# Pairs of one score and one maximum in the TensorE order of a causal attention kernel

### Which function is being tuned?

```python
q = q * cos + _rotate_every_two(q) * sin
k = k * cos + _rotate_every_two(k) * sin
scores = jnp.einsum('bhqd,bhkd->bhqk', q, k) * scale
scores = scores + mask[None, None]          # -inf where kpos > qpos
attn = jax.nn.softmax(scores.astype(jnp.float32), axis=-1).astype(q.dtype)
out = jnp.einsum('bhqk,bhkd->bhqd', attn, v)
```

### What does the change do?

A pair on TensorE may now be two scores, two maxima, or one of each; the plan counts scores and maxima singly. Where a pair holds one of each, they lie in opposite halves of the array, since maxima are now made with the upper half first. The maxima may run ahead of the scores by 160 single pieces, or to the end of the next task, where they could run four tasks ahead. The weights of the plan have other values, and there are two more of them. Masks of the diagonal are issued for both members of a pair, half by half. The cost constants that the plan works with keep their values. The plan no longer sorts the chosen banks by number. What each matmul, reduction and exponential computes stays the same.

```diff
-LEAD = 4
+LEAD = 160
...
     def take(n):
-        banks = sorted(sorted(free, key=lambda b: (free[b], b))[:n])
+        banks = sorted(free, key=lambda b: (free[b], b))[:n]
         return banks, max(free[b] for b in banks)
...
-            if main in rows and s - PROBS < val:
-                banks, ready = take(2)
-                begins = begin_at(max(ready, rows[main]), "pair")
-                choices.append((act - begins + PACE * max(begins - pe, 0), "score", begins, banks))
...
-            if n <= main + LEAD and not (turn and late_nm is not None) and (n < QRING or n - QRING in main_end):
...
-                choices.append((dve - begins + MOST_BIAS + PACE * max(begins - pe, 0), "most", begins, banks))
+        if main in rows and s - PROBS < val:
+            s_ready = rows[main]
+            after_s = (score + 1) // JH
+            if after_s == s or after_s < len(STEPS) and STEPS[after_s][0] == main and after_s - PROBS < val:
+                begins = begin_at(max(both_free, s_ready), "pair")
+                choices.append((act - begins + PACE * max(begins - pe, 0), "scores", begins, two))
+        if n is not None and (n <= main + 1 or most - score <= LEAD) and not (turn and late_nm is not None) \
+                and (n < QRING or n - QRING in main_end):
+            m_ready = main_end[n - QRING] + LOAD_NS if n >= QRING else 0.0
+            after_m = (most + 1) // RTILES
+            if after_m == i or after_m < len(UNITS) and UNITS[after_m][0] == n:
+                begins = begin_at(max(both_free, m_ready), "pair")
+                choices.append((dve - begins + MOST_BIAS + PACE * max(begins - pe, 0), "maxima", begins, two))
+        if s_ready is not None and m_ready is not None:
+            begins = begin_at(max(both_free, s_ready, m_ready), "pair")
+            choices.append((BOTH_ACT * act + (1 - BOTH_ACT) * dve - begins + BOTH_BIAS + PACE * max(begins - pe, 0),
+                            "both", begins, two))
...
+        if kind in ("scores", "maxima", "both"):
+            parts = {"scores": "ss", "maxima": "mm", "both": "sm"}[kind]
...
+                streams, masks = max(streams, w), max(masks, mask)
+            pe_order.append(("pair", work, after))
...
-PACE = 5.69
-MOST_BIAS, SMALL_BIAS = -233.34, 1204.49
-VALUES_BIAS, VALUES_STEP, VALUES_AGAIN = 1557.84, 14.18, 1579.51
+PACE = 9.83
+MOST_BIAS, SMALL_BIAS = -576.1, 1084.0
+BOTH_ACT, BOTH_BIAS = 0.16, -586.5
+VALUES_BIAS, VALUES_STEP, VALUES_AGAIN = 2742.3, 329.2, 1804.9
...
+            def pair(work, after):
...
+                banks_read(after)
+                for kind, at, place, to in work:
+                    if kind == "score":
+                        score(at, place, to)
+                    else:
+                        most(at, place, to)
+                for half in range(RTILES):
+                    for kind, at, place, to in work:
+                        if kind == "score" and step_diag(at):
+                            score_mask(at, place, to, half)
+                        elif kind == "most" and unit_diag(at):
+                            most_mask(at, place, to, half)
...
             def most(i, r, from_bank):
                 n, t, kc, b = UNITS[i]
-                dve.wait_ge(most_done, RTILES * i + r + 1)
+                dve.wait_ge(most_done, RTILES * i + RTILES - r)
```

More of the change, by code:

```diff
@@ L112, in plan @@
     late_nm = turn = norm = None
-    at, pair, val = 0, 0, 0
-    pairs = JP * len(STEPS)
+    most, score, val = 0, 0, 0
     def take(n):
-        banks = sorted(sorted(free, key=lambda b: (free[b], b))[:n])
+        banks = sorted(free, key=lambda b: (free[b], b))[:n]
         return banks, max(free[b] for b in banks)
@@ L147, in maxima_of @@
         turn = (dve + CUT_NS, n)
-    while pair < pairs or val < len(STEPS) or at < len(UNITS) or turn or norm:
+    while score < JH * len(STEPS) or val < len(STEPS) or most < RTILES * len(UNITS) or turn or norm:
         choices = []
-        main = STEPS[pair // JP][0] if pair < pairs else len(TASKS)
-        if pair < pairs:
-            s = pair // JP
-            if main in rows and s - PROBS < val:
-                banks, ready = take(2)
-                begins = begin_at(max(ready, rows[main]), "pair")
-                choices.append((act - begins + PACE * max(begins - pe, 0), "score", begins, banks))
-        if at < len(UNITS):
-            n = UNITS[at][0]
-            if n <= main + LEAD and not (turn and late_nm is not None) and (n < QRING or n - QRING in main_end):
-                banks, ready = take(2)
-                begins = begin_at(max(ready, main_end[n - QRING] + LOAD_NS if n >= QRING else 0.0), "pair")
-                choices.append((dve - begins + MOST_BIAS + PACE * max(begins - pe, 0), "most", begins, banks))
+        main = STEPS[score // JH][0] if score < JH * len(STEPS) else len(TASKS)
+        two, both_free = take(2)
+        one, one_free = take(1)
+        s, i = score // JH, most // RTILES
+        n = UNITS[i][0] if i < len(UNITS) else None
+        s_ready = m_ready = None
+        if main in rows and s - PROBS < val:
[15 more added lines that the diff above has]
+                            "both", begins, two))
@@ L164, in plan @@
         for kind, small in (("turn", turn), ("norm", norm)):
             if small:
[L166 to L169, removed]
+                begins = begin_at(max(one_free, small[0]), "turn")
+                choices.append((SMALL_BIAS + PACE * max(begins - pe, 0), kind, begins, one))
@@ L170, in plan @@
+        if val < s and not (norm and LAST[STEPS[val][0]] == val):
             begins = begin_at(max(exp_end[val], pv_free if STEPS[val][1] == 0 else 0.0), "values")
-            choices.append((VALUES_BIAS - VALUES_STEP * (pair // JP - val) + (VALUES_AGAIN if mode == "values" else 0)
+            choices.append((VALUES_BIAS - VALUES_STEP * (s - val) + (VALUES_AGAIN if mode == "values" else 0)
                             + PACE * max(begins - pe, 0), "values", begins, None))
@@ L174, in plan @@
         after = read_by(banks) if banks else None
[L175 to L206, removed]
-                else:
-                    late_nm = n
-            at, pe, mode = at + 1, begins + max(w * PE_COLUMN + PE_FIXED, PE_LEAST) + masks, "pair"
@@ new lines, in plan @@
+        if kind in ("scores", "maxima", "both"):
+            parts = {"scores": "ss", "maxima": "mm", "both": "sm"}[kind]
+            work, streams, masks = [], 0.0, 0.0
+            for part, bank in zip(parts, banks):
+                if part == "s":
+                    s, j = divmod(score, JH)
+                    w, mask = step_width(s), MASK_S_NS if step_diag(s) else 0
+                    ready = begins + w * PE_COLUMN + mask + PE_TO_ACT
+                    if j == 0 and s >= PROBS:
+                        ready = max(ready, pv_end[s - PROBS] + PE_TO_ACT)
+                    on_act(("exp", s, j, bank), ready, w * ACT_COLUMN + ACT_FIXED, bank)
+                    exp_end[s] = act + ACT_TO_PE + (SELECT_NS if step_diag(s) else 0)
+                    work.append(("score", s, j, bank))
+                    score += 1
+                    if j == JH - 1 and LAST[main] == s:
+                        main_end[main] = act
+                        if main + QRING < len(TASKS):
+                            sp_order.append((act, "queries", main + QRING))
+                        if s in LAST_OF_QUAD:
+                            g = LAST_OF_QUAD.index(s)
+                            for k in range(CHUNKS * g + KRING, min(CHUNKS * (g + 1) + KRING, CHUNKS * QUADS)):
+                                sp_order.append((act, "keys", k))
+                else:
+                    i, r = divmod(most, RTILES)
+                    w, mask = unit_width(i), MASK_M_NS if unit_diag(i) else 0
+                    on_dve(("most", i, RTILES - 1 - r, bank), begins + w * PE_COLUMN + mask + PE_TO_DVE,
+                           w * DVE_COLUMN + DVE_FIXED, bank)
+                    work.append(("most", i, RTILES - 1 - r, bank))
+                    most += 1
+                    if late_nm is not None:
+                        maxima_of(late_nm)
+                        late_nm = None
+                    if most == RTILES * (LAST_UNIT[n] + 1):
+                        if n == 0 or n == len(TASKS) - 1:
+                            maxima_of(n)
+                        else:
+                            late_nm = n
+                streams, masks = max(streams, w), max(masks, mask)
+            pe_order.append(("pair", work, after))
+            pe, mode = begins + max(streams * PE_COLUMN + PE_FIXED, PE_LEAST) + masks, "pair"
@@ L210, in plan @@
         elif kind == "turn":
-            pe_order.append(("turn", turn[1], None, banks, after))
-            pe, mode = begins + TURN_NS, "turn"
-            on_act(("turn", turn[1], None, banks[0]), pe + PE_TO_ACT, CW * ACT_COLUMN + ACT_FIXED, banks[0])
+            pe_order.append(("turn", (turn[1], banks[0]), after))
```

(85 more changed lines are left out.)

### Where does the old version spend its time?

How to read it: one execution, slowest core, us unless ns; L and a number is a source line. 1 busy time by engine, 2 the same in 40 slices (tenths; PEclk the granted TensorE clock), 3 DMA queues, 4 the chain that set the end, 5 groups by cost and what they waited for, 6 DMA issues and landing times. The chain is left out here.

```text
span 2006.1 us, 37062 instructions
## 1 busy us (share of the span) xinstructions
PE 1882.1 (94%) x13224; PEld 954.3 (48%) x13224; DVE 1652.2 (82%) x2905; ACT 1375.9 (69%) x2739; POOL 243.4 (12%) x219
## 2 busy tenths in 40 slices
PE   7838999999999999999999999999999998979998
PEld 4525443443545444353544444444434334658886
DVE  5967999999899999999799999979999901548886
ACT  3423666668687777878777777777887896666553
POOL 4720000000000000000000000000000000854442
PEclk9976999989899999999999999999999998989999
DMA  5862100000103000000300000010000003212330
GB/s 175 228 182 70 30 17 15 18 18 1 27 20 89 10 10 9 9 11 2 80 18 10 9 9 3 11 33 10 1 2 2 1 2 131 85 50 95 105 105 32
DMA packets 58715, 87.10 MB, mean 43 GB/s; under 512 B 9428, under 2 KB 31444, under 8 KB 58552
## 3 DMA queue, kind: packets, MB, share of 16 engines
q1 hardware_dynamic: 58552, 84.89, 14.6%
HBM read 58.19 MB, written 20.97 MB: 39 GB/s over the span
## 5 line engine op out<-in xcount | busy, mean ns | idle before, releaser
L941 DVE TENSOR_REDUCE mx<-banks 128x1 f32<-128x512 f32 (+3 forms) x2304 | 1310.4, 637 | 132.7 <-PE banks L847 101.3
L911 ACT ACTIVATE prob<-banks 128x512 f32<-128x512 f32 (+3 forms) x2304 | 1114.7, 609 | 323.1 <-PE banks L823 244.9
L884 PE MATMUL banks<-prob,v_all 128*17 128x512 f32 (+3 forms) x4608 | 578.4, 575 | 0.0
L847 PE MATMUL banks<-k_aug,q_aug 48*128 48x512 f32 (+3 forms) x2304 | 517.9, 444 | 52.5 <-POOL later_h L979 29.6
L823 PE MATMUL banks<-q_aug,k_aug 52*128 52x512 f32 (+3 forms) x2304 | 523.9, 453 | 15.8 <-DMA q_aug<-small_rows 12.1
L823 PEld LDWEIGHTS banks<-q_aug,k_aug 52*128 52x128 f32 x2304 | 228.9, 189 | 410.4 <-ACT prob L911 294.5
L847 PEld LDWEIGHTS banks<-k_aug,q_aug 48*128 48x128 f32 x2304 | 232.9, 191 | 304.7 <-ACT prob L911 199.9
L988 POOL CAST nm_p<-nm 128x16 fp32r<-128x16 f32 x32 | 6.8, 211 | 1437.5 <-DVE nm L947 1437.5
L884 PEld LDWEIGHTS banks<-prob,v_all 128*17 128x17 f32 x4608 | 76.8, 95 | 157.2 <-ACT prob L911 86.3
L855 PEld LDWEIGHTS banks<-id_h,later_h 64*128 64x128 f32 x1024 | 99.5, 204 | 3.1
L855 PE MATMUL banks<-id_h,later_h 64*128 64x128 f32 x1024 | 97.1, 266 | 0.0
(11 more groups left out here) (117 smaller groups left out, 1435.1 us busy)
## 6 DMA issues: line engine op xcount, KB each, us to landing
parts_scratch<-p SPq DMA_DIRECT2D x64, 256.0 KB, 4.2
w_s<-in_w SPq DMA_DIRECT2D x16, 1024.0 KB, 5.6
xs<-in_x SPq DMA_DIRECT2D x16, 512.0 KB, 4.6
q_aug<-parts_scratch SPq DMA_DIRECT2D x64, 128.0 KB, 2.5
k_aug<-parts_scratch SPq DMA_DIRECT2D x64, 128.0 KB
cs<-in_rope SPq DMA_DIRECT2D x8, 512.0 KB, 5.9
q_aug<-parts_scratch SPq DMA_DIRECT2D x64, 64.0 KB, 2.5
k_aug<-parts_scratch SPq DMA_DIRECT2D x64, 64.0 KB
```

The costliest lines, as they stand in the source:

```text
L847: mm = nc.tensor.matmul(bank(banks[r])[:, 0:width], q_aug[rows, n % QRING, b, t * P:(t + 1) * P], k_aug[rows, b, key_slot(n, kc)[0], 0:wid ...
L884: mm = nc.tensor.matmul(pv[32 * j:32 * j + VW, q0:CW], v_all[:, g, kb, j, :], prob[:, s % PROBS, j, q0:CW], start=(kb == 0), stop=(s == LA ...
L911: nc.scalar.activation(prob[:, s % PROBS, j, q0:CW], bank(from_bank)[:, q0:CW], ACT.Exp, scale=float(HD) ** -0.5).then_inc(act_read, 1)
L941: nc.vector.tensor_reduce(mx[:, n % QRING, r, b, t, kc:kc + 1], bank(from_bank)[:, 0:unit_width(i)], AX_X, ALU.max).then_inc(dve_read, 1)
```

### How long did it take before?

| | before |
|---|---|
| time, median of 3 (lowest to highest) | 2004.99 us (2001.13 to 2005.98) |
| the profiled execution: its time, its span | 2008.02 us, 2006.1 us |
| PE busy, share of the span | 1882.1 us, 94% |
| DVE (VectorE) busy | 1652.2 us, 82% |
| ACT (ScalarE) busy | 1375.9 us, 69% |
| maxima on DVE (line 941) | 2304 instructions, 1310.4 us busy, 132.7 us idle just before them |
| exponentials on ACT (line 911) | 2304 instructions, 1114.7 us busy, 323.1 us idle just before them |
| granted TensorE clock, mean of the span | 0.958 |

### What happened to the run time?

Change in run time: -2.2%.

The changed kernel takes 1958.24 us (median of 4, 1956.77 to 1960.61), beside 2005.49 us for the kernel before (2001.13 to 2008.83). The ratio is 0.9779, with a 95% interval of 0.9764 to 0.9793: 2.2% faster.

The account below looks back on a forecast made before the run. The prediction took the order in which engines delay each other to set the pace, with VectorE having least slack. Two fifths of its 125 us idle time, 50 us, off 2005 us gave 1955 us, between 1915 and 2004 us.

Parts of the forecast that it names:

- the reader with the least slack: Mid attention: VectorE, busy 186.53 and 177.85 us in two stretches of 200 us, against ScalarE's 154.45 and 155.40.
- a stand of TensorE on ScalarE's banks: Attention: TensorE waiting for ScalarE to empty a bank, 234.0 us in 370 waits; mixing should less often leave VectorE empty.
- two fifths: Attention: the share of VectorE's idle time expected to come back, 50 us.
- 125 us: Seven stretches of attention: VectorE's idle time, about 9%, the most to be had in the body.
- The way to slower: Some 2000 pairs each taking 0.06 us longer, 120 us, ending near 2030 us; chance of slower by over 0.3%: 0.13.
- slack of 95 us: TensorE's room, about 95 us, between the starts of two pairs and the pace of VectorE.
- 0.33 us: Distance between the starts of two pairs on TensorE, set beside 0.61 us that a bank's maximum costs VectorE.
- the last 60 us: End of attention: about 60 us that do not shrink, with ScalarE alone busy, 47.86 of 50 us.

Follow-up runs that it names:

- control: Changed kernel with the mixed choice taken out and the lead rule and six weights of before put back, leaving only the bookkeeping: 2016.02 us, ratio 1.0078 to the kernel before.

### Why was the prediction right?

The predicted 1955 us was 3 us off. The engine that limits and the way in which the change helps were right. The size given to mixing was too large, a gain of the lead was left out, and the two errors cancelled.

- **What bounds attention.** I had said that VectorE is the reader with the least slack and that its idle time is all there is to win. That holds: before and after, its idle time before maxima fell by 55.2 us and the span by 48.6 us. Over eight kernels, with spans from 1957.5 to 2021.9 us, the span less this idle time stays between 1873 and 1891 us. ScalarE's idle time does not go with the time in this way: the kernel without the mixed choice has more of it than the kernel before, 337.5 us for 323.1 us, and a span that is 17.6 us shorter.
- **The main cause.** VectorE is starved less, and the largest part of that comes from issuing one score and one maximum together where the plan finds it fitting. With the mixed choice alone taken out, the changed kernel took 1990.95 us, not 1958.24 us. With the weights then chosen anew for pairs of one kind it took 1994.43 us. TensorE's granted clock, as a mean over an execution, differs between kernels and moves the time; at an equal 0.963 the spans are 1989.4 us for this refitted kernel and 1955.0 to 1958.8 us for the changed one. With the old weights and the old lead, at 0.956, mixing took the span from 2010.6 us to 1983.4 and 1985.1 us. So mixing is worth 26 to 33 us.
- **How it works.** I expected that a stand of TensorE on ScalarE's banks would empty VectorE less often. That is what happened: from 200 to 1500 us TensorE's loads ahead of scores and maxima stand for ScalarE nearly as long, 396 us after and 416 us before, but VectorE waits for new maxima 103 times and not 208 times. Before, two long stands made 21.3 us of these waits and 206 short ones the other 79.3 us. After, all 103 are short and come to 52.7 us. Without mixing, but with the new lead, they are 205 short ones again, 84.4 us, so it is mixing that removes short waits. A mixed pair needs no fewer banks than another: any pair takes the two banks that come free first. What differs is that each reader gets one new bank and not one reader two. That this is the reason is argued and was not isolated; the kernel with 1744 mixed pairs for 1318 took 2009.95 us, so mixed pairs are no gain where they do not fit the order.
- **The size: two fifths of 125 us, 50 us.** No row stood behind the two fifths, and that the sum hit is in part luck. The 125 us were near, since VectorE idles 114 us from 200 to 1600 us before. But I gave the whole gain to mixing, which is worth 26 to 33 us, and nothing to the bound on the lead, which I had not costed. With the lead of four tasks put back alone the kernel took 1973.32 us, so the bound of 160 pieces is worth 15 us, and much the same at equal clock (spans of 1970.7 and 1971.3 us at 0.963). By the rule of the plan, the four tasks after a quad's longest one are the shortest ones, with 16 + 32 + 48 + 64 = 160 maxima, about 100 us of VectorE's work; it finishes them and must stand until the long task ends. The two long stands before, 9.6 and 11.7 us, are gone after.
- **What the rest of the change does.** At 0.963 the span went from 1999 to 2001 us before to 1955 to 1959 us after, some 43 us; mixing, 26 to 33 us, and the lead, some 14 us at this clock, make up all of it. The new bookkeeping alone, with no mixing and the old weights and lead, took 2016.02 us, 15 us more than before, but at a lower clock: at 0.958 its span was 2007.7 us, and that of the kernel before 2006.1 and 2009.1 us. From mixing with the old weights and lead (1986.05 us) to mixing with the new weights and the old lead (1973.32 us) it is 13 us, but the nearest executions in clock, 0.959 and 0.961, are 1980.1 and 1976.3 us. So little or nothing is left for the weights.
- **The way to slower.** I had feared that mixed pairs, which alternate the half of the array that comes first, would each take 0.06 us longer and so use up a slack of 95 us; where the 95 us come from, the prediction does not say. The trace shows no such cost. Where two pairs with 512 columns in all their matmuls follow each other directly, 200 to 1500 us, their starts lie 0.339 us apart in the median before, and two mixed pairs after lie 0.337 us apart, so the 0.33 us that I had read was typical. These distances contain waits; the closest tenth lies within 0.235 us, before and after. The Trainium skill, TensorEngine Tiling (Array Packing), section Key Properties, says that different tiles of the array can load weights and multiply in parallel; the trace agrees, with the two matmuls of a mixed pair 0.01 us apart.
- **The end.** I held that the last 60 us stay. They did: there ScalarE alone was busy for 47.86 of 50 us before, and for 48.26 of 50 us after.

### What carries over to other kernels?

Where one in-order engine feeds two readers two buffers at a time from a common pool, let it also feed one buffer to each: here that removed about half of the short waits of the reader with the least slack. Such a choice is worth something only where the order uses it well, and more of it can lose all of the gain. Bound a producer's lead in pieces of work and not in tasks of unequal size, for a reader that has run far ahead over the short tasks stands idle while the long one ends. And where differences are near 1%, compare executions of equal granted clock before giving a difference to the code.

### What did the runs show of the hardware?

TensorE's clock fell to half, from 2.4 to 1.2 GHz, for spells of 3 to 20 us in the course of attention. Ahead of such a spell and through it TensorE was busy 99% of the time, by records whose ends are modelled. The control and the kernel with 1744 mixed pairs have the longest such spells. These are the control's windows from 600 us (busy us of PE, PEld, DVE, ACT, POOL, then the granted clock):

```profile
600.00:650.00 50.00, 49.54 (x462) 26.27 (x462) 46.35 (x86) 36.90 (x86) 0.45 (x2) 1.00 0.34 89
650.00:700.00 50.00, 49.68 (x342) 23.11 (x334) 39.45 (x72) 32.49 (x67) 0.45 (x2) 0.80 0.04 10
700.00:750.00 50.00, 49.15 (x392) 21.67 (x390) 46.45 (x83) 40.40 (x84) 0.45 (x2) 1.00 0.04 10
```

At a granted clock of 0.80 VectorE did 39.45 us of work, at 1.00 around it 46.4 us: with part of the stretch at half clock TensorE fed both readers less. From 200 to 1650 us such spells add up to 72 us before, 58 us after, 17 us without the mixed choice, 109 us in the control and 123 us with 1744 mixed pairs. At half clock at most half of a spell is lost, so the clock gives at most 7 us of the 48.6 us that separate the profiles before and after.

How much time goes with the clock, the executions of one kernel show: the control from 2007.7 us at 0.958 to 2022.2 us at 0.950, the kernel with 1744 mixed pairs from 2001.6 us at 0.955 to 2022.2 us at 0.944, the kernel before from 1992.9 us at 0.969 to 2010.4 us at 0.953. Several kernels keep to a range of their own, as 0.969 to 0.973 without the mixed choice and 0.959 to 0.963 with the weights refitted, so the order of the work has a part in it. What in an order sets off a spell was not tested.
